# A patch embedding with relative-position attention and a small network: weights' first products, load order, instruction orders and the normalisation of attention changed

## The chip, the cores and the metric

The kernel runs on one core of one Trainium2 chip. Its time is measured in device microseconds for one execution. The engines that the text names are TensorE (PE, matrix products), VectorE (DVE), ScalarE (ACT), GpSimd (POOL) and the synchronisation engine (SP), which issues most of the DMA transfers. All five have an instruction stream of their own, work in the order in which it is written, and meet at semaphores.

## The reference, cut to what matters

Everything is 32-bit floating point. Sixteen images of 49 patches go through three parts.

```python
# part 1: tokens
h = _layernorm(patches, ln1_g, ln1_b)                 # 768 wide
h = _layernorm(einsum('bnd,ed->bne', h, W) + b, ln2_g, ln2_b)   # 192 wide
# part 2: 12 heads with relative positions; query = first normalisation of h
content = einsum('bind,bjnd->bnij', q + r_w_bias * SCALE, k)
pos = rel_shift_gather(einsum('bind,tnd->bnit', q + r_r_bias * SCALE, r_head))
attn_prob = softmax(content + pos, axis=-1)
attn_vec = einsum('bnij,bjnd->bind', attn_prob, v)
h = layernorm(query + attn_vec @ Wo + bo)
# part 3: 12 heads without positions, then a two-layer network with gelu;
# for half of the images three weighted narrower copies of both branches are summed
o = softmax(q @ k.T * scale) @ v ; x = x + o @ w_proj + b_proj
x = x + (gelu(norm(x) @ w1 + b1) @ w2 + b2)
```

In both softmaxes the kernel takes the probabilities without their division and divides the attended values by the row sums afterwards.

## The kernel before, in words

The 16 images are cut into four steps (`n` or `m`, 0 to 3) of two lanes (`w`, 0 and 1). A lane holds two images: 128 partitions, of which rows 0 to 48 and 64 to 112 are used. So each stage runs eight times, and attention sixteen times, as `a` = 0 is the attention with positions and `a` = 1 the one without.

The order on each engine is written out by hand as a list of calls at the end of that engine's block, for instance `transposes(0, 0, 0)`, `attend(0, 0, 0)`. All lanes and steps are interleaved there. Each call first waits on the semaphores of what it reads. Between the calls on TensorE stand calls of `stay_busy(w, bank, count)`: they multiply a block of the weights by itself, `count` times, into a bank whose content nobody reads.

Start: SP loads `wtok` (the embedding's weights), the transposed tiles `xT` of both lanes, the tiles `xt` of both lanes, and then the weights for positions and queries. TensorE computes the weights' mean and shift (`weight_mean` and `embedding_shift`, by `gain_product`), VectorE folds them into the weights, and the embedding of step 0 follows. The embedding of later steps (`embed_part`) needs a loaded `xT`; the variance of the patches is taken from `xt` on ScalarE (`front_squares`).

Positions: `front_scores` writes the raw position products, ScalarE and VectorE copy them to `raw`, SP stores them to memory (`store_scores`) and loads them again with shifted rows (`load_scores`), which turns relative into absolute positions.

Attention: VectorE adds scores and positions, takes the maximum per head and subtracts it (`softmax_front`); ScalarE takes the exponential (`exp_scores`) into `prob`; TensorE transposes six blocks (`transposes`); ScalarE or VectorE copies them to `probT` in two halves (`transposed_probs`); `attend` multiplies them with the values and, in six more products with the matrix `summing`, forms every head's row sum, spread over the 16 columns of the head. VectorE inverts the 96x196 sums and multiplies (`attended`), and `project` multiplies with `wo` or `wproj`.

Then come the normalisations: VectorE takes the moments, GpSimd adds the epsilon and takes the power -0.5 (`rsqrt`), and VectorE applies both (`twice_normalised`, `mlp_input`). The network runs in chunks: `fc1`, `gelu` on ScalarE, `fc2`.

SP's loads stand in one list too: a load that has to wait there keeps all later loads from being issued.

Of the kernel before, what the change touches and what calls it, by code (L numbers as in the profile page):

```python
# [10 lines left out]
P = 128  # L11
# [8 lines left out]
D = 192  # L20
# [34 lines left out]
def vit_tower(nc, x, x_t, w_tok, w_qc, w_qt, w_kt, w_v, r_kernel, pos_t, w_o, w_qkv, w_proj, w_fc1, w_fc2,  # L55
              rows, cols6, cols2, gumbel, ident_in, out):
    with ExitStack() as ctx:
        def sb(name, shape):
            return ctx.enter_context(nc.sbuf_tensor(name, shape, F32))
# [47 lines left out]
        zero = sb("zero", [P, 1])  # L107
        table_out = sb("table_out", [P, 32])
# [26 lines left out]
        inv = lane_sb("inv", [DC, 4 * TOK])  # L135
# [23 lines left out]
        summing = sb("summing", [P, 2 * DV])  # L159
# [19 lines left out]
        zeroed_a = sem("zeroed_a")  # L179
        setup_mm = sem("setup_mm")  # L180
# [32 lines left out]
        pT_mm = [lane_sem("pT_mm_a"), lane_sem("pT_mm_b")]  # L213
        pT_ready = [[lane_sem(f"pT_ready_{a}{h}") for h in range(2)] for a in "ab"]
        pv_mm = [lane_sem("pv_mm_a"), lane_sem("pv_mm_b")]
        avT_ready = [lane_sem("avT_ready_a"), lane_sem("avT_ready_b")]
# [92 lines left out]
        def _(sp):  # L309
# [50 lines left out]
            for w in lanes:  # L360
                load_xT(0, w)
            for w in lanes:
                load_x(0, w)
            for dst, src in ((rk, r_kernel), (post, pos_t)):
                sp.dma_start(dst[:], src).then_inc(keys_loaded, 16)
            sp.dma_start(wqt[:], w_qt).then_inc(rel_loaded, 16)
# [5 lines left out]
            for w in lanes:  # L372
                refill_xT(2, w)
# [3 lines left out]
            load_scores(0, 1)  # L377
            load_late()
            refill_x(1, 0)
            refill_x(1, 1)  # L380
            load_attention()
            load_network()
            refill_xT(3, 0)
            refill_xT(3, 1)
            refill_x(2, 0)
            refill_x(2, 1)
            refill_x(3, 0)
            refill_x(3, 1)
# [4 lines left out]
            store_scores(2, 0)  # L393
            store_scores(2, 1)
            load_scores(2, 0)
# [3 lines left out]
            load_scores(3, 0)  # L399
            load_scores(3, 1)  # L400
            store(0, 1)
            store(0, 0)
            store(1, 0)
            store(1, 1)
            store(2, 1)
            store(2, 0)
            store(3, 0)
            store(3, 1)
# [5 lines left out]
        def _(pool):  # L414
# [7 lines left out]
            for w in range(LANES):  # L422
                pool.memset(avT[w][:], 0.0)
                pool.memset(prob[w][:, :, :, TOK:ROW], 0.0)
            pool.memset(hid_all[:].rearrange("p j c (x t) -> p (j c x) t", t=ROW)[:, :, TOK:ROW],
# [64 lines left out]

            def once_normalised(n, w):
# [35 lines left out]
            rsqrt(0, 0, 0)  # L527
            rsqrt(0, 1, 0)
            rsqrt(0, 0, 1)
            rsqrt(0, 1, 1)  # L530
            rsqrt(0, 0, 2)
            rsqrt(0, 1, 2)
            hidden_shift(0, 1)
            query_bias(0, 0)
# [3 lines left out]
            patch_rsqrt(1, 0)  # L538
            patch_rsqrt(1, 1)
            rsqrt(1, 0, 1)  # L540
            rsqrt(1, 1, 1)
            front_h(1, 0)
            front_h(1, 1)
# [3 lines left out]
            front_query(1, 1)  # L547
            patch_rsqrt(2, 1)
            patch_rsqrt(2, 0)
            rsqrt(0, 0, 3)  # L550
            rsqrt(2, 1, 1)
            rsqrt(0, 1, 3)
            query_bias(1, 1)
            rsqrt_twice(0, 0, 4)
            rsqrt_twice(0, 1, 4)
            hidden_shift(1, 0)
            once_normalised(0, 1)
            rsqrt(2, 0, 1)
            hidden_bias(0, 1)
            front_h(2, 0)  # L560
            hidden_shift(1, 1)
            query_bias(1, 0)
            front_h(2, 1)
            rsqrt(2, 0, 2)
            once_normalised(0, 0)
            rsqrt(2, 1, 2)
            front_query(2, 0)
            front_query(2, 1)
            hidden_bias(0, 0)
            patch_rsqrt(3, 0)  # L570
            patch_rsqrt(3, 1)
            rsqrt(0, 0, 5)
            remainder(0, 0)
            rsqrt(3, 0, 1)
            rsqrt(0, 1, 5)
            remainder(0, 1)
            query_bias(2, 0)
            rsqrt(3, 1, 1)
            rsqrt(1, 0, 3)
# [1430 lines left out]
```

## Time and profile before

| | us |
|---|---|
| median of three runs | 213.36 (212.26 to 213.74) |
| the profiled execution, its own time | 213.15 |
| its span, first to last instruction | 211.4 |
| TensorE products (PE) busy | 192.7 |
| TensorE weight loads (PEld) busy | 163.7 |
| VectorE busy | 130.4 |
| ScalarE busy | 101.4 |
| GpSimd busy | 92.8 |

The durations of the text come from the profiled execution, whose time of 213.15 us is 0.21 below the median. A 32-bit product appears in the trace as two records on PE and two on PEld; a transposition as one. Products are pipelined, so that a group of records lasts less than the sum of its records, and an engine's busy time counts overlapping records once.

### The profile page before, as it was taken

To read this page: it belongs to the slowest core of one execution; us is meant where nothing else is said; L and a number is where in the kernel's file an instruction comes from. 1 tells how busy PE (TensorE), PEld (TensorE's weight loads), DVE (VectorE), ACT (ScalarE), POOL (GpSimd) and SP (SyncE) were. 2 spreads that over 40 slices of the span, in tenths; PEclk is the share of its full clock that TensorE was granted. 3 is DMA by queue.
4 is the path that set the end of the run, shared out by engine and by line. 5 is a ranking of instruction groups with operands and counts; after the bars stand their busy time and mean duration, and the time that the engine had idled before them with its cause. 6 is when DMAs were issued, how large, how long until landed. Compare 5 with 4: busy or idle time off the path is not lost.

```text
span 211.4 us, 6601 instructions
## 1 busy us (share of the span) xinstructions
PE 192.7 (91%) x2742; PEld 163.7 (77%) x2742; DVE 130.4 (62%) x300; ACT 101.4 (48%) x223; POOL 92.8 (44%) x189
## 2 busy tenths in 40 slices
PE   0999989938999899899989999999998999989994
PEld 0999769926778678678866977977788888879893
DVE  1287130486983779995549878766759874774301
ACT  6201441359635552574646475457763524652230
POOL 4036000689999986038994012692011076401300
PEclk9999999996999999999999999999999999999999
DMA  5898088994456000145000004610000000100101
GB/s 210 300 242 272 22 282 215 305 301 188 130 198 171 3 3 3 63 170 141 0 3 3 0 3 180 194 40 3 3 0 3 3 2 0 40 3 0 37 3 37
DMA packets 8512, 19.96 MB, mean 94 GB/s; under 512 B 1649, under 2 KB 3586, under 8 KB 8482
## 3 DMA queue, kind: packets, MB, share of 16 engines
q1 hardware_dynamic: 7794, 19.16, 28.4%
q8 instruction: 22, 0.36, 0.7%
q10 hardware_dynamic: 688, 0.38, 0.6%
q14 instruction: 8, 0.07, 0.1%
HBM read 14.81 MB, written 4.72 MB: 92 GB/s over the span
## 4 chain that ended last, share of the span: by engine, by line
PE 36%; DVE 8%; POOL 3%; issue 2%; ACT 1%; DVEq 0%; POOLq 0%
PE ps L1629 10%; PE ps L1611 8%; PE ps L1412 3%; PE ps L1545 3%; PE ps L1393 2%; DVE inv L1104 2%; PE ps L1558 2%; PE ps L1398 1%; DVE top L1051 1%; PE ps L1379 1%; PE ps L1514 1%; POOL h L462 1%; PE ps L1405 1%; PE ps L1364 1%; PE ps L1572 1%
## 5 line engine op out<-in xcount | busy, mean ns | idle before, releaser
L438 POOL TENSOR_TENSOR var_eps<-mv,norm_eps 128x1 f32<-128x1 f32 x34 | 7.4, 218 | 59.2 <-DVE mv L998 59.1
L793 ACT ACTIVATE hid<-ps,col 128x196 f32<-128x196 f32 x48 | 17.8, 423 | 25.8 <-PE ps L1611 25.7
L1611 PE MATMUL ps<-n2T,w 96*128 96x196 f32 (+2 forms) x120 | 25.4, 341 | 0.3 <-ACT n2T L694 0.3
L1104 DVE RECIPROCAL inv<-ps 96x196 f32<-96x196 f32 x16 | 22.0, 1372 | 4.8 <-PE ps L1398 4.6
L1611 PEld LDWEIGHTS ps<-n2T,w 96*128 96x128 f32 (+2 forms) x120 | 19.2, 186 | 3.4 <-issue 2.1
L439 POOL TENSOR_TENSOR rstd<-var_eps,minus_half 128x1 f32<-128x1 f32 x34 | 19.5, 572 | 2.7
L1629 PE MATMUL ps<-w_kept,hid 128*113 128x64 f32 (+2 forms) x144 | 20.3, 287 | 0.0
L1629 PEld LDWEIGHTS ps<-w_kept,hid 128*113 128x113 f32 x144 | 18.3, 178 | 1.3 <-issue 0.7
L687 ACT ACTIVATE prob<-sc 128x588 f32<-128x588 f32 x16 | 11.3, 705 | 16.0 <-DVE sc L1056 9.6
L1638 PE MATMUL ps<-wtok 128*128 128x128 f32 x126 | 18.6, 282 | 0.0
L1638 PEld LDWEIGHTS ps<-wtok 128*128 128x128 f32 x126 | 16.0, 191 | 2.4 <-issue 2.1
L1379 PE MATMUL ps<-ident,prob 113*128 113x113 f32 x96 | 12.9, 271 | 5.1 <-ACT prob L687 5.0
L1379 PEld LDWEIGHTS ps<-ident,prob 113*128 113x128 f32 x96 | 9.6, 143 | 7.3 <-ACT prob L687 6.7
L784 ACT ACT_TABLE_LOAD x11 | 14.1, 1283 | 0.2
L480 POOL TENSOR_TENSOR h_beta<-h,row 128x192 f32<-128x192 f32 x8 | 5.2, 657 | 17.4 <-DMA wo<-w_o_dram 17.4
L1545 PE MATMUL ps<-nT,wqkv 96*96 96x98 f32 x128 | 12.7, 251 | 0.0
L1545 PEld LDWEIGHTS ps<-nT,wqkv 96*96 96x96 f32 x128 | 11.6, 163 | 0.8
L488 POOL TENSOR_TENSOR qn_bo<-qn,row 128x192 f32<-128x192 f32 x8 | 4.7, 592 | 14.9 <-PE ps L1412 14.9
L1514 PE MATMUL ps<-qnT,wqk 49*64 49x196 f32 x96 | 10.3, 335 | 0.4 <-DVE v L1069 0.4
L1393 PEld LDWEIGHTS ps<-probT,v 128*32 128x32 f32 x384 | 6.9, 113 | 4.8 <-issue 4.5
L1393 PE MATMUL ps<-probT,v 128*32 128x49 f32 x384 | 9.1, 214 | 1.0 <-DVE probT L1076 1.0
L1076 DVE COPY probT<-ps 128x339 f32<-128x339 f32 x18 | 8.8, 503 | 1.8 <-PE ps L1379 1.8
(139 smaller groups left out, 418.5 us busy)
## 6 DMA issues: line engine op xcount, KB each, us to landing
raw_scores<-raw SPq DMA_DIRECT2D x8, 480.0 KB, 2.9
posS<-raw_scores SPq DMA_DIRECT2D x32, 116.1 KB, 2.9
xt<-x_dram SPq DMA_DIRECT2D x8, 384.0 KB, 7.4
xT_even<-x_t_dram SPq DMA_DIRECT2D x4, 384.0 KB, 6.8
xT_odd<-x_t_dram SPq DMA_DIRECT2D x4, 384.0 KB, 11.8
w<-w_fc_dram SPq DMA_DIRECT2D x2, 576.0 KB, 10.9
out_dram<-res SPq DMA_DIRECT2D x8, 96.0 KB, 1.7
wtok<-w_tok_dram SPq DMA_DIRECT2D x1, 576.0 KB, 4.0
```

What stands on the lines that cost most here:

```text
L439: pool.tensor_tensor(rstd[w][:, i, 0:1], var_eps[w][:, i, 0:1], minus_half[:, 0:1], ALU.pow).then_inc(done, 1)
L687: act.activation(dst, src, ACT.Exp).then_inc(prob_ready[a][w], 1)
L784: act.activation(table_out[:, tables[0]:tables[0] + 1], zero[:], function)
L793: last = act.activation(blocks(hid_all[:, j, i, :]), ps[w][:, bank, i * BOTH:(i + 1) * BOTH].rearrange("p (x t) -> p x t", t=TOK), ACT.Gel ...
L1104: link(dve.reciprocal(inv[w][:], ps[w][0:DC, B, 4 * TOK:8 * TOK]))
L1379: last = pe.transpose(ps[w][:, m // 3, (m % 3) * P:(m % 3) * P + ROWS], prob[w][0:ROWS, m, :, :].rearrange("p r t -> p (r t)"), ident[0:RO ...
L1393: pe.matmul(ps[w][part, B, first:first + TOK], vals[:, b, m, :], probT[w][:, m, b * ROW:b * ROW + TOK], start=True, stop=True)
L1514: last = pe.matmul(ps[Q_LANES[i]][r * ROW:(r + 1) * ROW, C, (m % 2) * BOTH:(m % 2 + 1) * BOTH], wqk[half, m, :], blocks(qnT_all[half, m // ...
L1545: last = pe.matmul(ps[w][0:DC, bank, c * 2 * TOK:(c + 1) * 2 * TOK], cols, tokens(nT, w, kc), start=(kc == 0), stop=(kc == 1))
L1611: last = pe.matmul(dst, w1[a:b, kc, cols], blocks(n2T_all[a:b, kc, :]), start=(opened and k == 0 and not (small and i > 0)), stop=(k == le ...
L1629: last = pe.matmul(ps[1][0:ROWS, D3, w * D:w * D + KEEP[v]], hid[w][:, j, i, 0:ROWS], weights[:, c + i, :], start=(j == 0 and i == 0 and w ...
L1638: pe.matmul(ps[w][:, bank, 0:P], wtok[:, 0, 0:P], wtok[:, 0, 0:P], start=True, stop=True)
```

## The change

1. TensorE multiplies a tile of zeros (`warm`) by itself seven times before it waits for the weights. VectorE clears the tile and the bank that the products go to; ScalarE then clears one bank less.
2. SP loads lane 0's `xT` and `xt` first, then the position weights, then lane 1's. The second `xt` of both lanes stands ahead of the first store of scores, and the second even `xT` behind the score loads.
3. `summing` and its six products are gone. VectorE sums the probabilities per head out of `prob` and inverts the 12 sums (`prob_sums`); ScalarE or VectorE writes each inverse 16 times side by side (`widen`); TensorE transposes the two halves (`spread_sums`); ScalarE or VectorE copies them (`spread_out`); VectorE multiplies (`attended`). The transposed inverses lie in bank A, where the first half of the transposed probabilities was and where `input_sum` writes next, so `spread_sums` waits for that half's copy, and `input_sum` for `spread_out`.
4. `values` on ScalarE copies each half's 64 partitions alone, into tiles that GpSimd clears once.
5. Six of the eight `mlp_input` go from VectorE to GpSimd, and three `n2_columns` from ScalarE to VectorE; the other calls are divided anew between ScalarE and VectorE in places.
6. The lists of all engines have a new order. TensorE's `stay_busy` products are 52 instead of 63.

The core of the diff:

```diff
             sp.dma_start(wtok[:], w_tok).then_inc(tok_loaded, 16)
-            for w in lanes:
-                load_xT(0, w)
-            for w in lanes:
-                load_x(0, w)
+            load_xT(0, 0)
+            load_x(0, 0)
             for dst, src in ((rk, r_kernel), (post, pos_t)):
                 sp.dma_start(dst[:], src).then_inc(keys_loaded, 16)
+            load_xT(0, 1)
+            load_x(0, 1)
...
             for w in lanes:
-                refill_xT(2, w)
+                refill_x(1, w)
             store_scores(0, 0)
             store_scores(0, 1)
             load_scores(0, 0)
             load_scores(0, 1)
+            refill_xT(2, 0)
+            refill_xT(2, 1)
             load_late()
-            refill_x(1, 0)
-            refill_x(1, 1)
             load_attention()
             load_network()
+            refill_xT(3, 1)
+            refill_x(2, 1)
             refill_xT(3, 0)
-            refill_xT(3, 1)
             refill_x(2, 0)
-            refill_x(2, 1)
+            refill_x(3, 1)
             refill_x(3, 0)
-            refill_x(3, 1)
...
+            def normalised(n, w, i, src, dst, twice=0):
+                pool.wait_ge(rstd_ready(i)[w], norm_count(n, i))
+                return pool.tensor_scalar(dst, src, mv[w][:, i, 0:1], rstd[w][:, i, twice:twice + 1],
+                                          ALU.subtract, ALU.mult)
...
+            def mlp_input(n, w):
+                if n > 0:
+                    pool.wait_ge(n2T_mm[w], n)
+                normalised(n, w, 5, f2[w][:], nr2[w][:]).then_inc(nr2_ready[w], 1)
...
+            def widen(n, w, a):
+                act.wait_ge(inv_ready[w], 2 * n + a + 1)
+                act.activation(wide[w][:], inv[w][:].unsqueeze(2).to_broadcast([P, HEADS, DV]), ACT.Copy).then_inc(wide_ready[w], 1)
+
+            def spread_out(n, w, a):
+                act.wait_ge(spread_mm[w], 2 * n + a + 1)
+                act.activation(spread[w][:, :, 0:ROWS], turned(ps[w][0:DC, A, 0:2 * P]),
+                               ACT.Copy).then_inc(spread_ready[w], 1)
...
             exp_scores(0, 1, 0)
-            transposed_probs(0, 0, 0, 0)
+            small_biases()
+            front_squares(2, 1)
+            transposed_probs(0, 1, 0, 1)
             small_projection()
-            transposed_probs(0, 1, 0, 1)
+            spread_out(0, 1, 0)
             front_squares(2, 0)
-            front_squares(2, 1)
             kept_weights(0)
+            kept_weights(1)
             front_queries(1, 1, C)
...
             dve.memset(zero[:], 0.0).then_inc(zeroed_v, 1)
+            dve.memset(warm[:], 0.0)
+            dve.memset(ps[1][:, D3, :], 0.0).then_inc(warm_ready, 1)
...
+            def prob_sums(n, w, a):
+
+                dve.wait_ge(prob_ready[a][w], n + 1)
+                link(dve.tensor_reduce(sums[w][:], prob[w][:, :, :, 0:TOK].rearrange("p m r t -> p (m r) t"), AX_X, ALU.add))
+                dve.reciprocal(inv[w][:], sums[w][:]).then_inc(inv_ready[w], 1)
+
             def attended(n, w, a):
-                dve.wait_ge(pv_mm[a][w], n + 1)
-                link(dve.reciprocal(inv[w][:], ps[w][0:DC, B, 4 * TOK:8 * TOK]))
+                dve.wait_ge(pv_mm[w], 2 * n + a + 1)
+                dve.wait_ge(spread_ready[w], 2 * n + a + 1)
                 dve.tensor_tensor(avT[w][:].rearrange("p c (b t) -> p (c b) t", b=2)[:, :, 0:TOK],
                                   ps[w][0:DC, B, 0:4 * TOK].rearrange("p (x t) -> p x t", t=TOK),
-                                  inv[w][:].rearrange("p (x t) -> p x t", t=TOK), ALU.mult).then_inc(avT_ready[a][w], 1)
+                                  spread[w][:].rearrange("p c (b t) -> p (c b) t", b=2)[:, :, 0:TOK],
+                                  ALU.mult).then_inc(avT_ready[w], 1)
...
-                for m in range(PAIRS):
-                    part = slice(m % 3 * 2 * DV, (m % 3 + 1) * 2 * DV)
-                    first = (4 + m // 3 * 2) * TOK
-                    last = pe.matmul(ps[w][part, B, first:first + 2 * TOK], summing[:], blocks(probT[w][:, m, :]),
-                                     start=True, stop=True)
-                last.then_inc(pv_mm[a][w], 1)
+                        last = pe.matmul(ps[w][part, B, first:first + TOK], vals[:, b, m, :],
+                                         probT[w][:, m, b * ROW:b * ROW + TOK], start=True, stop=True)
+                last.then_inc(pv_mm[w], 1)
+
+            def spread_sums(n, w, a):
+
+                pe.wait_ge(wide_ready[w], 2 * n + a + 1)
+                pe.wait_ge(pT_ready[a][0][w], n + 1)
+                for c in range(2):
+                    last = pe.transpose(ps[w][0:DC, A, c * P:c * P + ROWS],
+                                        wide[w][0:ROWS, c * PAIRS:(c + 1) * PAIRS, :].rearrange("p n d -> p (n d)"),
+                                        ident[0:ROWS, 0:ROWS])
+                last.then_inc(spread_mm[w], 1)
...
+            pe.wait_ge(warm_ready, 1)
+            for _ in range(7):
+                pe.matmul(ps[1][:, D3, 0:P], warm[:], warm[:], start=True, stop=True)
             pe.wait_ge(zeroed_a, 1)
             pe.wait_ge(tok_loaded, TOK_LOADED)
             pe.wait_ge(wtok_c_ready, 1)
             weight_mean()
             embedding_shift()
             first_embed(0)
+            positions()
             first_embed(1)
-            stay_busy(0, C, 4)
-            positions()
-            stay_busy(0, C, 3)
             position_weights()
+            content_weights()
             front_queries(0, 0, FRONT)
-            content_weights()
+            stay_busy(1, D3, 1)
+            front_scores(0, 0)
+            stay_busy(0, D3, 6)
             front_queries(0, 1, FRONT)
-            front_scores(0, 0)
-            stay_busy(0, D3, 5)
+            stay_busy(0, D3, 1)
             front_scores(0, 1)
...
             transposes(0, 0, 0)
             stay_busy(0, D3, 1)
             transposes(0, 1, 0)
+            stay_busy(0, D3, 8)
+            spread_sums(0, 1, 0)
+            spread_sums(0, 0, 0)
+            attend(0, 1, 0)
             attend(0, 0, 0)
             input_sum(0, 0)
...
```

## Rows read from the trace of the kernel before

**Rows 1.** The page: busy time of each engine, share of the span, instructions.

```profile
PE 192.7 (91%) x2742; PEld 163.7 (77%) x2742; DVE 130.4 (62%) x300; ACT 101.4 (48%) x223; POOL 92.8 (44%) x189
```

**Rows 2.** Busy time by stretch; then granted clock, DMA share, GB/s.

```profile
core 0: us, PE busy (x) PEld busy (x) DVE busy (x) ACT busy (x) POOL busy (x), PEclk, DMA share, GB/s
0.00:60.00 60.00, 49.47 (x617) 43.29 (x617) 29.82 (x94) 25.98 (x55) 26.80 (x63) 0.97 0.72 225
60.00:205.00 145.00, 139.93 (x2107) 117.40 (x2108) 99.99 (x206) 74.67 (x166) 66.05 (x127) 1.00 0.14 43
...
25.00:50.00 25.00, 20.26 (x304) 17.69 (x305) 9.63 (x19) 10.60 (x30) 10.26 (x20) 0.97 0.88 269
...
49.00:50.00 1.00, 1.00 (x32) 0.88 (x33) 0.59 (x2) 0.98 (x4) 0.92 (x2) 0.50 0.62 241
52.00:53.00 1.00, 1.00 (x38) 0.78 (x38) 0.97 (x2) 1.00 (x3) 1.00 (x2) 1.00 0.43 157
```

**Rows 3.** Timeline of PE at the start: start, duration, operation, records, idle before.

```profile
5.09 4.18 PE L1642 MATMUL ps<-wtok,gain_768th 128*128 128x192 f32 x12 [5.09 <-DVE gain_768th L968]
9.06 3.07 PE L1642 MATMUL ps<-wtok,col 128*128 128x192 f32 x12
11.96 4.10 PE L1428 MATMUL ps<-wtok_c,xT_even 128*128 128x193 f32 x24
```

**Rows 4.** Timeline of all engines, 25 to 56 us.

```profile
25.50 2.25 SPq L321 DMA_DIRECT2D raw_scores<-raw  x2
...
33.51 0.90 SPq L311 DMA_DIRECT2D xt<-x_dram  x2
...
39.56 0.94 ACT L708 ACTIVATE xt<-xt,emb_mm_odd 128x768 f32<-128x768 f32 x1 [3.12 <-DMA xt<-x_dram]
...
43.08 0.42 DVE L1150 SCALAR_TENSOR_TENSOR emb<-emb_mm_odd,rstd,tok_bias 128x192 f32<-128x192 f32 x1 [3.80 <-POOL rstd L455]
...
43.77 0.69 ACT L687 ACTIVATE prob<-sc 128x588 f32<-128x588 f32 x1
...
48.13 1.06 PE L1379 MATMUL ps<-ident,prob 113*128 113x113 f32 x6 [2.58 <-ACT prob L687]
...
48.31 1.93 ACT L757 ACTIVATE wproj_small<-wproj_large,gum_sum 64x64 f32<-64x64 f32 x6
...
52.32 1.25 ACT L757 ACTIVATE w_kept<-w,gum 128x1152 f32<-128x1152 f32 x1
...
55.74 1.03 PE L1483 MATMUL ps<-wrel,qnT 49*32 49x240 f32 x32
```

**Rows 5.** Instruction groups by line and form: busy us, mean ns, idle before.

```profile
L1104 DVE RECIPROCAL inv<-ps 96x196 f32<-96x196 f32 x16 | 22.0, 1372 | 4.8 <-PE ps L1398 4.6
L1051 DVE TENSOR_REDUCE top<-sc 128x12 f32<-128x588 f32 x8 | 6.1, 766 | 0.3
L471 POOL TENSOR_SCALAR qn<-h,mv,rstd 128x192 f32<-128x192 f32 x6 | 6.0, 1011 | 0.0
L1105 DVE TENSOR_TENSOR avT<-ps,inv 96x196 f32<-96x196 f32 x16 | 5.7, 358 | 0.6
L1011 DVE TENSOR_SCALAR nr<-f,mv,rstd 128x192 f32<-128x192 f32 x8 | 3.0, 370 | 1.6 <-POOL rstd L439 1.6
L713 ACT ACTIVATE qnT<-ps 113x226 f32<-113x226 f32 x7 | 2.4, 356 | 4.9 <-PE ps L1462 4.9
L979 DVE COPY wtok_mean<-ps 128x192 f32<-128x192 f32 x1 | 0.4, 357 | 3.8 <-PE ps L1642 3.8
L968 DVE TENSOR_SCALAR gain_768th<-col 128x6 f32<-128x6 f32 x1 | 0.2, 173 | 3.5 <-DMA wtok<-w_tok_dram 3.5
```

**Rows 6.** The chain that ended last: start, duration in PE's stream, line, records.

```profile
116.75 0.34 PE ps L1398 x12
...
121.08 0.91 PE ps L1638 x8
...
136.21 0.20 PE ps L1364 x2
```

**Rows 7.** VectorE's second normalisation: shortest, median and longest of eight, in ns.

```profile
L1011 DVE TENSOR_SCALAR nr<-h,mv,rstd x8: 379/389/636, 60.6 to 176.2; 128x192 f32<-128x192 f32 x8
```

## What was predicted, before the changed kernel was seen

> **What bounds the kernel now.** I read four views. First the engines' busy times: TensorE (PE) is busy 192.7 of 211.4 us, VectorE (DVE) 130.4, ScalarE (ACT) 101.4, GpSimd (POOL) 92.8 [rows 1]. The reader should see that only PE comes near the span. But the 63 filler products of `stay_busy`, two records each, are in that number, so 91% is not 91% of useful work.
>
> Second, the same split by stretch [rows 2]. Up to 60 us PE is idle for 60.00 - 49.47 = 10.5 us; from 60 to 205 us only for 145.00 - 139.93 = 5.1 us. So there are two problems: the front waits, the rest is a PE stream that gets shorter only if products or fillers leave it.
>
> Third, PE's timeline at the start [rows 3]. Its first product starts at 5.09 us, with the weights' arrival. The first 12 records take until 9.06, 0.33 us each; 24 records of the same width take 4.10 us from 11.96 on, 0.17 each. The first pace is half of the second, as 1.2 GHz is of 2.4. The change of pace lies near 10.9 us, about 5.8 us after PE began. The profile writes a granted clock of 1.00 in this stretch, so here the spacing tells and the clock column does not.
>
> Fourth, the timeline from 25 to 56 us [rows 4]. The first position scores are stored at 25.50. The second group of image tiles (`xt`) is issued at 33.51, behind them, and ACT squares it at 39.56 after 3.12 us of waiting for it. ACT works in order, so the exponential of the first softmax comes at 43.77, though its input was there before; DVE waited 3.80 us until 43.08 on the same squares. PE waits 2.58 us for the second exponential until 48.13 and then runs at a granted 0.50, 1.2 GHz, still at 49 to 50 us; it has 1.00, 2.4 GHz, again at 52 [rows 2].
>
> **The change, part by part.** The profiled execution took 213.15 us, 1.75 around its span of 211.4; the median of the three runs is 213.36. I sum from 213.15.
>
> *Early products.* Seven products of zeros start when two DVE memsets are done, near 1.7 us, and at half pace take 7 x 0.46 = 3.2 us, twice 0.91/4 [rows 6]. They end by 4.9, before the weights are there, so they cost nothing; if they ran over, each would cost 0.46. If the clock rises 5.8 us after the first product as before, it rises at 7.5: seven of the first 12 records go slowly, the rest and the next 12 fast, and the first embedding starts at 10.4 instead of 11.96 [rows 3]: 1.6 us. The bounds are 0 (zeros raise nothing) and 6.87 - 4.10 = 2.8 (all 24 fast). I take 1.6, the row's own delay moved.
>
> *Loads and first orders.* Lane 0 gets its tile first, and its query is no longer behind lane 1's chain. I follow PE, DVE and POOL by their row durations to a first store at 21 to 22.5 instead of 25.50. The second `xt` loads stand in SP's queue before the stores, so ACT squares at 32 to 33 and the first exponential comes near 38. That is 5 to 6 us, but not all is kept. SP now issues the second `xT` pair, 0.79 MB, behind the eight score loads, and then late, attention and network weights. From the second store on, 5.4 MB (tile shapes) stand before the end of lane 1's third `xt`. At 269 GB/s [rows 2] that is 20 us, so it lands near 45. On ACT its squares stand before a probability copy, the six scalings of `small_projection` (1.93 us) and the copy `spread_out`; then come lane 0's squares (0.94 and a read-out) and two `kept_weights` (1.25 for the larger) [rows 4] before the next queries. The second step's position scores then start on PE near 52.4 instead of 55.74 [rows 4]: 3.3 us, the clock's 1.6 included, since this DMA wait swallows what was gained earlier. Bounds: 0 if the load is some 3 us later, 5.5 if it is not in the way.
>
> *Attention.* Per head group it removes, 16 times, twelve records of `summing` on PE, 0.34 us in the stream [rows 6], and the DVE reciprocal of 96x196, 1.372 us [rows 5]. It adds on DVE a sum over 128x588 to 128x12, like the maximum of that shape, 0.766, and a reciprocal of 128x12. The last has no row: 12/196 of 1.372 is 0.08, an operation on six columns takes 0.173 [rows 5]; I take 0.2, the sum being nearer to fixed cost, with 0.06 and 1.37 as ends. Then a copy to 128x192 (0.357; nine on ACT, seven on DVE), two transpositions on PE (0.20, rows 6) and a copy of 96x226 (0.356, rows 5; six on ACT, ten on DVE). The multiplication stays, 0.358. DVE: -22.0 + 16 x 0.97 + 7 x 0.36 + 10 x 0.40 = 0, and nine probability copies move from DVE to ACT, which has room. After 60 us there are 14 of the 16: PE loses 14 x 0.34 = 4.8 and gains 14 x 0.20 = 2.8, net 2.0. After the exponential the new branch takes 0.97 + 0.36 + 0.20 + 0.36, about 1.9 to 2.3 us with hops, beside the transposed probabilities' own path, where before 1.37 us followed the last product. In most places PE has 1.4 to 2.2 us of other work between the two, so I count no wait; without that cover each costs up to 1 us.
>
> *Fillers and orders.* 63 products become 52; from 60 us on, 31 become 19. At 0.91/4 = 0.23 each [rows 6] that is 2.6 us, if nothing new waits there; if the waits stay, 0.
>
> *Six `mlp_input` on POOL.* Each takes about 1.01 instead of 0.370 [rows 5], 0.64 more on the way to the network block, less one hop. PE has other heads' work there; I count 0, at most 6 x 0.64 = 3.8. Four more memsets on POOL and a narrower clearing on ACT lie under the first loads: 0. The last image's columns now go on ACT and DVE at once, below 0.5; not counted.
>
> Sum: 3.3 + 2.0 + 2.6 = 7.9 us; 213.15 - 7.9 = **205.2 us**.
>
> **A rule against it.** Seven of the widening copies are DVE copies inside SBUF. In one of eight rows a DVE scaling `nr` took 636 ns instead of 389 [rows 7] while POOL worked without a gap: 0.25 us. Seven such delays are 1.8 us, mostly under cover, so I add none. The Trainium skill, "SBUF — State Buffer", section "Who interferes with whom", says that such a DVE copy and a GpSimd instruction exclude each other for the whole of an instruction. The row agrees that there is a delay, not that it is a whole one.
>
> **The rivals.**
> - *Forecast, 0.60*: front and stream both gain.
> - *One of them gains, 0.22*: the third `xt` holds ACT longer, or fillers only turn into idle. Without the front 213.15 - 4.6 = 208.6, without the stream 209.9. For it: ACT waited 3.12 us for exactly such a load [rows 4]. Against: 5.1 idle us after 60 show few waits [rows 2].
> - *The new branch becomes PE's wait, 0.10, slower*: `spread_sums` stands in PE's order and waits for the widened inverse and the first probability copy; attention, the projections and all behind it wait too. It decides from 7.9/16 = 0.5 us per head group; with sum and inverse uncovered, 0.97, it is 213.15 - 7.9 + 15.5 = 220.8. For it: PE's 2.58 us wait for an exponential [rows 4], and DVE, which now sums in the middle of its order. Against: the reciprocal that is gone was longer.
> - *No real change, 0.05*: fillers stood where PE has to wait, the front's gain is given back to the later weights, and the clock's 1.6 are left: 211.6.
> - *Whole-instruction exclusion, 0.03*: seven widening copies each wait for a POOL instruction of 1.01 [rows 5], all on the path: 205.2 + 7 = 212.2. It is the rule above of the Trainium skill, taken in full.
>
> **How the numbers follow.** Within 1% of 213.36 is 211.2 to 215.5, about what a measurement tells from no change. Faster: 0.60 + 0.22 = 0.82; same: 0.05 + 0.03 = 0.08; slower 0.10. The lower end takes the clock's upper bound (1.2 more), half of the idle after 60 (2.5) and 1 of the front's bound: 200.5. The upper end holds the single gains: 210.5. Outside are the last three cases and little more.
>
> **What would show it.** Right: the first 24 weight records end near 10.4 us; first score store at 21 to 22.5; second step's position scores near 52.4; a DVE sum of 0.77 and a reciprocal near 0.2; PE idle after 60 us (to the last 6 us) about 5. Wrong: the first products still at half pace to 11 us; the third `xt` landing after 48; transpositions of the inverse preceded by idle of 0.5 us and more; DVE or ACT busy without gaps in the later stretch.

## The result, and the profile after

The changed kernel takes 208.1 us (median, 206.7 to 209.1) beside 213.25 for the one before in the same runs: a ratio of 0.975, interval 0.971 to 0.979. Where executions of one kernel differ by more than 1.5%, the medians and ratios in this document take the shorter ones alone. The changed kernel's profiled execution took 207.8, its span 206.0, which is 5.4 less than 211.4. The first rows are the page's busy times, as in [rows 1].

```profile
PE 190.1 (92%) x2574; PEld 161.4 (78%) x2574; DVE 128.0 (62%) x328; ACT 103.8 (50%) x235; POOL 99.8 (48%) x199
```

The busy time by stretch answers to [rows 2].

```profile
0.00:60.00 60.00, 50.98 (x613) 45.21 (x613) 30.70 (x96) 25.61 (x54) 28.05 (x66) 0.94 0.73 225
60.00:199.60 139.60, 135.75 (x1943) 113.09 (x1944) 96.64 (x230) 77.50 (x180) 71.77 (x134) 1.00 0.14 45
48.00:49.00 1.00, 0.00 (x0) 0.00 (x0) 0.00 (x0) 1.00 (x4) 1.00 (x2) 0.50 0.22 82
52.00:53.00 1.00, 1.00 (x4) 0.98 (x4) 0.01 (x1) 1.00 (x2) 0.00 (x0) 0.50 0.00 0
```

After 60 us TensorE is busy for 135.75 us instead of 139.93 and idle for 3.85 instead of 5.07: 5.4 us are gained there. In the front nothing is. The next rows are TensorE's timeline at the start and around the second step [rows 3, 4].

```profile
1.66 3.36 PE L1795 MATMUL ps<-warm 128*128 128x128 f32 x14 [1.66 <-DVE ps L1016]
4.98 3.02 PE L1751 MATMUL ps<-wtok,gain_768th 128*128 128x192 f32 x12
7.84 2.11 PE L1751 MATMUL ps<-wtok,col 128*128 128x192 f32 x12
9.79 2.13 PE L1537 MATMUL ps<-wtok_c,xT_even 128*128 128x193 f32 x12
...
44.71 0.79 PE L1506 MATMUL ps<-ident,wide 113*96 113x113 f32 x4 [0.94 <-DVE probT L1133]
49.22 1.53 PE L1497 MATMUL ps<-probT,v 128*32 128x49 f32 x48 [3.72 <-ACT probT L681]
...
55.76 1.04 PE L1592 MATMUL ps<-wrel,qnT 49*32 49x240 f32 x32 [0.17 <-DVE qnT L1146]
```

The first embedding starts 2.2 us earlier than before (9.79, not 11.96). The position scores of the second step start at 55.76; before it was 55.74 [rows 4]. In between TensorE waits 3.72 us for a probability copy, and at 52 us it still has a granted 0.50, 1.2 GHz. ACT's timeline says what the copy waited for.

```profile
36.84 0.71 ACT L727 ACTIVATE prob<-sc 128x588 f32<-128x588 f32 x1 [2.29 <-DVE sc L1113]
40.42 0.70 ACT L727 ACTIVATE prob<-sc 128x588 f32<-128x588 f32 x1 [0.80 <-DVE sc L1113]
...
47.71 0.93 ACT L748 ACTIVATE xt<-xt,emb_mm_even 128x768 f32<-128x768 f32 x1 [5.10 <-DMA xt<-x_dram]
...
48.64 0.43 ACT L681 ACTIVATE probT<-ps 128x339 f32<-128x339 f32 x1
```

The first exponential comes 6.9 us earlier than before [rows 4]. Then ACT, in order, waits 5.10 us for the third group of tiles (`xt`), with the copy behind it. SP's queue issued that load as follows (start, duration of the issue).

```profile
21.54 3.57 SPq L329 DMA_DIRECT2D raw_scores<-raw  x2
...
32.77 1.82 SPq L364 DMA_DIRECT2D w<-w_fc_dram  x2
34.63 0.46 SPq L322 DMA_DIRECT2D xT_odd<-x_t_dram  x1
35.14 0.49 SPq L319 DMA_DIRECT2D xt<-x_dram  x1
35.67 0.64 SPq L322 DMA_DIRECT2D xT_odd<-x_t_dram  x1
36.35 12.74 SPq L319 DMA_DIRECT2D xt<-x_dram  x2
```

The new way to the sums costs what its groups show (busy, mean ns; then idle before).

```profile
L1169 DVE TENSOR_REDUCE sums<-prob 128x12 f32<-128x588 f32 x16 | 12.1, 753 | 1.2 <-ACT prob L727 1.0
L1170 DVE RECIPROCAL inv<-sums 128x12 f32<-128x12 f32 x16 | 3.6, 228 | 0.5
L1182 DVE COPY wide<-inv 128x192 f32<-128x192 f32 x7 | 1.7, 245 | 0.0
L686 ACT ACTIVATE wide<-inv 128x192 f32<-128x192 f32 x9 | 3.2, 358 | 2.3 <-DVE inv L1170 2.3
L1175 DVE TENSOR_TENSOR avT<-ps,spread 96x196 f32<-96x196 f32 x16 | 5.5, 347 | 5.9 <-PE ps L1497 5.3
```

### The profile page after: what moved, and what is told of

Same layout as the page of the kernel before. It is cut to its first block, busy times and chain, and to the rows that moved or that the text cites. A ratio compares the mean times of both kernels' runs of the same rounds, so it can differ in the third digit from the quotient of the medians.

```text
span 206.0 us, 6347 instructions
## 1 busy us (share of the span) xinstructions
PE 190.1 (92%) x2574; PEld 161.4 (78%) x2574; DVE 128.0 (62%) x328; ACT 103.8 (50%) x235; POOL 99.8 (48%) x199
## 4 chain that ended last, share of the span: by engine, by line
PE 56%; POOL 15%; DMA 7%; DVE 7%; ACT 4%; issue 4%; SPq 3%; DVEq 0%; POOLq 0%
PE ps L1720 11%; PE ps L1738 8%; DMA xt<-x_dram 6%; PE ps L1521 5%; PE ps L1654 4%; PE ps L1497 3%; PE ps L1592 3%; POOL rstd L449 3%; PE ps L1751 2%; PE ps L1623 2%; PE ps L1483 2%; PE ps L1667 2%; PE ps L1537 2%; PE ps L1514 2%; PE ps L1795 2%
## 5 line engine op out<-in xcount | busy, mean ns | idle before, releaser
L448 POOL TENSOR_TENSOR var_eps<-mv,norm_eps 128x1 f32<-128x1 f32 x34 | 6.6, 193 | 58.2 <-DVE mv L1055 58.0
L1747 PE MATMUL ps<-wtok 128*128 128x128 f32 x104 | 15.1, 282 | 0.0
L1747 PEld LDWEIGHTS ps<-wtok 128*128 128x128 f32 x104 | 13.0, 191 | 1.9 <-issue 1.8
L1483 PE MATMUL ps<-ident,prob 113*128 113x113 f32 x96 | 12.6, 267 | 1.9 <-ACT prob L727 1.9
L1169 DVE TENSOR_REDUCE sums<-prob 128x12 f32<-128x588 f32 x16 | 12.1, 753 | 1.2 <-ACT prob L727 1.0
L1654 PE MATMUL ps<-nT,wqkv 96*96 96x98 f32 x128 | 12.6, 251 | 0.0
L681 ACT ACTIVATE probT<-ps 128x339 f32<-128x339 f32 x23 | 9.6, 454 | 4.9 <-PE ps L1483 4.8
L1623 PE MATMUL ps<-qnT,wqk 49*64 49x196 f32 x96 | 10.4, 335 | 0.3 <-DVE v L1126 0.3
L1537 PE MATMUL ps<-wtok_c,xT_odd 128*128 128x193 f32 x48 | 9.0, 332 | 0.4 <-ACT raw L760 0.4
L1175 DVE TENSOR_TENSOR avT<-ps,spread 96x196 f32<-96x196 f32 x16 | 5.5, 347 | 5.9 <-PE ps L1497 5.3
```

What stands on the lines that cost most here:

```text
L1169: link(dve.tensor_reduce(sums[w][:], prob[w][:, :, :, 0:TOK].rearrange("p m r t -> p (m r) t"), AX_X, ALU.add))
L1483: last = pe.transpose(ps[w][:, m // 3, (m % 3) * P:(m % 3) * P + ROWS], prob[w][0:ROWS, m, :, :].rearrange("p r t -> p (r t)"), ident[0:RO ...
L1537: last = pe.matmul(ps[w][:, bank, 0:D + 1], src[w][:, c, :], wtok_c[:, c, :], start=(c == 0), stop=(c == KC - 1))
L1623: last = pe.matmul(ps[Q_LANES[i]][r * ROW:(r + 1) * ROW, C, (m % 2) * BOTH:(m % 2 + 1) * BOTH], wqk[half, m, :], blocks(qnT_all[half, m // ...
L1654: last = pe.matmul(ps[w][0:DC, bank, c * 2 * TOK:(c + 1) * 2 * TOK], cols, tokens(nT, w, kc), start=(kc == 0), stop=(kc == 1))
L1747: pe.matmul(ps[w][:, bank, 0:P], wtok[:, 0, 0:P], wtok[:, 0, 0:P], start=True, stop=True)
```

## The experiments

**Where the front's gain went: five runs.** Theory 1 says that the third tile's load, through ACT's order, holds the attention products. The rival is another chain, on GpSimd, that sets the time of the next step anyway.

*The copy ahead of the squares.* ACT's list alone:

```diff
-            front_squares(2, 1)
             transposed_probs(0, 1, 0, 1)
             small_projection()
             spread_out(0, 1, 0)
+            front_squares(2, 1)
```

> The changed kernel with one call moved on ScalarE: the squares of lane 1's third xt come behind the copy of the transposed probabilities, small_projection and spread_out, no longer ahead of them. Theory 1 (the load of that xt, through ScalarE's order, holds the whole front): the copy comes near 43 us instead of 48.64, TensorE does not idle 3.7 us before the first attended values and keeps its clock; the queries of step 1 then wait for lane 0's third xt and two kept_weights, so the position scores of step 1 start near 53.5 to 54 instead of 55.76. Time 206.0 to 206.8, ratio to the kernel before 0.966 to 0.970. Theory 2 (GpSimd holds the front and its stretch from 56 to 85 us gives nothing back): no change from 208.1, ratio 0.973 to 0.978.

205.7 us, ratio 0.965 (0.962 to 0.969). TensorE's timeline:

```profile
45.52 0.79 PE L1506 MATMUL ps<-ident,wide 113*96 113x113 f32 x4 [0.94 <-DVE probT L1133]
46.24 0.89 PE L1497 MATMUL ps<-probT,v 128*32 128x49 f32 x48
...
53.60 1.84 PE L1592 MATMUL ps<-wrel,qnT 49*32 49x240 f32 x32 [1.33 <-ACT qnT L753]
```

The 3.72 us before the attention products are gone. The position scores come 2.2 us earlier, the end 2.4 by the medians (1.3 between the two profiled executions, 207.8 and 206.5).

*The third tiles ahead of the network's weights.* SP's list alone:

```diff
-            load_network()
-            refill_xT(3, 1)
             refill_x(2, 1)
-            refill_xT(3, 0)
             refill_x(2, 0)
+            load_network()
+            refill_xT(3, 1)
+            refill_xT(3, 0)
```

> The changed kernel with one thing moved in SP's list: both lanes' third xt are loaded ahead of the two network weights and of the last two xT, 1.2 MB and 0.4 MB earlier. Theory 1: the xt lands near 43 instead of 47.7, the copy on ScalarE comes near 44.5, TensorE's idle stretch before the attended values shrinks from 3.7 us below 1, the position scores of step 1 start near 52 to 53; 204.6 to 206.5, ratio 0.959 to 0.968. Theory 2: 208, ratio 0.973 to 0.978. A third way: the network weights, now later, hold kept_weights on ScalarE beyond 50 us and hand the wait on, then 207 to 208 with a wait of ScalarE on the weights.

204.6 us, ratio 0.961 (0.957 to 0.965). ACT and TensorE:

```profile
43.56 0.94 ACT L748 ACTIVATE xt<-xt,emb_mm_even 128x768 f32<-128x768 f32 x1 [0.68 <-DMA xt<-x_dram]
```

```profile
44.90 0.79 PE L1506 MATMUL ps<-ident,wide 113*96 113x113 f32 x4 [2.04 <-DVE probT L1133]
45.62 1.16 PE L1497 MATMUL ps<-probT,v 128*32 128x49 f32 x48
...
53.10 1.04 PE L1592 MATMUL ps<-wrel,qnT 49*32 49x240 f32 x32
```

The tile is squared 4.1 us earlier, and the position scores start 2.7 us earlier. Theory 1 stands: two edits that share nothing but this wait each bring 2.4 to 3.5 us.

*Both together.*

> The changed kernel with both earlier remedies: the third tile's loads ahead of the network's weights, and on ACT its squares behind the probability copy. Theory 1 (both take away one and the same wait): the same as the loads alone, 204 to 204.8 us, the attended values near 45.5. Rival (two waits in a row, each worth its own): the two gains of 2.4 and 3.5 us add up, 202.2.

204.3 us, ratio 0.958 (0.954 to 0.962), where the load alone has 0.961: one wait, not two. Behind the earlier load ACT's new order had little left to give, 0.3 us, while the earlier load still brings 1.4 in ACT's new order (205.7 to 204.3).

*The zero products*, first taken out of the changed kernel, then put alone into the kernel before.

```diff
             pe.wait_ge(warm_ready, 1)
-            for _ in range(7):
-                pe.matmul(ps[1][:, D3, 0:P], warm[:], warm[:], start=True, stop=True)
```

> The changed kernel without the seven products of zeros. If the 2.2 us that the first embedding gained (9.79 against 11.96) reach the end, this is 2 us slower, 210, ratio 0.983 to 0.987. By theory 1 the front waits for DMA transfers that do not depend on them, so they are swallowed: 208.1 and no more than 0.5 beside it, ratio 0.972 to 0.978, the first embedding at 12 us again and the attended values still after 47.7 us.

208.1 us, ratio 0.978 (0.975 to 0.982) beside the changed kernel's 0.975. Without them the 24 weight records end late, and yet the position scores start only 0.3 us later:

```profile
4.92 4.18 PE L1751 MATMUL ps<-wtok,gain_768th 128*128 128x192 f32 x12 [4.92 <-ACT ps L666]
8.89 2.71 PE L1751 MATMUL ps<-wtok,col 128*128 128x192 f32 x12
11.44 2.13 PE L1537 MATMUL ps<-wtok_c,xT_even 128*128 128x193 f32 x12
...
56.09 1.04 PE L1592 MATMUL ps<-wrel,qnT 49*32 49x240 f32 x32 [0.17 <-DVE qnT L1146]
```

> The kernel before with one part of the change alone: the seven zero products at the start (and the narrower clearing that they need). In the changed kernel the same products brought the first embedding forward by 2.2 us and were worth nothing in the end, because a load held ACT later. Theory 1 (in the kernel before the second tile's load is issued only behind the scores' stores, which TensorE releases, so an earlier start moves the load too): 211 to 211.8 us, the first store near 23.5 instead of 25.50, position scores of the second step near 54. Rival (SP's queue and the bytes in it set the arrival, whatever TensorE does): 213.1, the second tile still squared at 39.5. No theory expects more than 2.2 us.

212.2 us, ratio 0.994 (0.991 to 0.998), between the two expectations. In the old order the earlier start moves the second tile's load too: it is issued at 31.99 instead of 33.51, and the position scores come at 53.73 instead of 55.74. So 1.65 us at the first embedding (11.44 and 9.79) become 0.3 behind the changed kernel's load, while in the kernel before 2.0 us at the position scores become 1.0 (medians) to 1.2 (ratio) at the end. The traced execution, 211.1 us, keeps all 2.0; the executions of this version scatter from 210.7 to 213.6, so what becomes of the rest stays open.

**What the fallen clock costs.** In the version with the tiles first, TensorE idles 2.04 us ahead of the transpositions, and the microsecond from 50 to 51 has a granted clock of 0.50.

```profile
50.00:51.00 1.00, 1.00 (x5) 0.98 (x4) 0.74 (x3) 1.00 (x2) 0.92 (x3) 0.50 0.91 350
```

Nine more fillers cover that idle time.

```diff
-            stay_busy(0, D3, 8)
+            stay_busy(0, D3, 17)
             spread_sums(0, 1, 0)
```

> The changed kernel with the third tile's loads ahead of the network's weights, and 17 fillers instead of 8 ahead of the first transposition of the widened inverse, where TensorE idled 2.04 us and was then granted 0.50 until 53. Theory (the fallen clock costs what the half-rate work there takes longer): the clock stays at 1.00 from 44.9 on, transpositions near 0.40 instead of 0.79 and the first 48 attention products near 0.9 instead of 1.16, position scores of the second step at 51 to 52 instead of 53.1, 203 to 204 us. Rival (ACT, with its 1.44 us wait for the network's weights, and DVE set the time of the position scores, not TensorE's pace): the clock stays up but the position scores stay at 53 and the time at 204.3 to 204.8. Slower than 205 if the fillers push the transposition back.

204.3 us, ratio 0.958 (0.954 to 0.961). The clock stays up:

```profile
50.00:51.00 1.00, 0.46 (x4) 0.28 (x4) 0.93 (x4) 0.95 (x2) 0.95 (x2) 1.00 0.73 294
```

```profile
45.91 0.55 PE L1506 MATMUL ps<-ident,wide 113*96 113x113 f32 x4
46.39 0.90 PE L1497 MATMUL ps<-probT,v 128*32 128x49 f32 x48
...
50.84 0.45 PE L1571 MATMUL ps<-ident,qn 113*113 113x113 f32 x2 [0.54 <-POOL qn L481]
...
51.84 1.04 PE L1592 MATMUL ps<-wrel,qnT 49*32 49x240 f32 x32
```

The position scores come 1.3 us earlier (51.84), as the theory has it, but the time is the rival's: the spans differ by 0.6 (202.1 and 202.7) and the medians by 0.3, within the intervals. TensorE now waits 0.54 us for GpSimd on the way.

That the nine fillers held the clock up isn't shown by this pair of traces. The version without them has a mean granted clock of 0.983 in its traced execution (204.5 us), but of 0.998 to 1.000 in its three others (204.1 to 205.8), so the fall of the clock in the trace isn't what its time comes from. And the version with both edits, without the nine, idles as long and keeps its clock:

```profile
45.22 0.79 PE L1506 MATMUL ps<-ident,wide 113*96 113x113 f32 x4 [2.05 <-DVE probT L1133]
```

```profile
50.00:51.00 1.00, 0.54 (x4) 0.29 (x3) 0.86 (x3) 1.00 (x1) 1.00 (x3) 1.00 0.82 326
```

Its position scores come at 52.19. What the nine do show is a steadier clock: all six executions with them have a mean of 0.999 or 1.000, the five of the version with both edits 0.983 to 1.000. The version with the nine and the one with both edits are the fastest measured.

**What the new sums are worth.** First the old sums in the new orders: the products with `summing` and the inverse of 96x196 are back, and the calls of the new way are gone.

```diff
+                link(dve.reciprocal(inv[w][:], ps[w][0:DC, B, 4 * TOK:8 * TOK]))
...
-            prob_sums(0, 0, 0)
-            widen(0, 0, 0)
-            spread_out(0, 0, 0)
-            spread_sums(0, 0, 0)
```

> The changed kernel, its orders and loads, with the sums of before: six products with summing in attend and a reciprocal of 96x196 in attended; prob_sums, widen, spread_sums and spread_out are left out. TensorE gets 16 x 0.14 = 2.2 us of work more, VectorE about nothing, ScalarE and the two hops less; each attention has 1.4 us of reciprocal behind its last product again. If only TensorE's stream counts: 2 us slower, 210.1, ratio 0.983 to 0.988. If the shorter way from the attended values to the projection is what the change is worth: 3 to 6 us slower, 211 to 214, ratio 0.99 to 1.003. If the new branch costs as much as it saves: 208, ratio 0.973 to 0.978.

222.6 us (222.0 to 229.8 in all four executions), ratio 1.045 (1.041 to 1.048): 14.5 us more than the changed kernel, far outside all three expectations. The position scores of the second step are 2.8 us later than there (58.52). After 60 us TensorE is idle for 153.70 - 141.53 = 12.2 us, 8.3 more than in the changed kernel:

```profile
60.00:213.70 153.70, 141.53 (x2135) 116.75 (x2128) 100.52 (x205) 75.43 (x169) 73.41 (x139) 1.00 0.14 44
```

```profile
PE ps L1480 <- DVE avT L1163: 6.7, 11, 1.1
```

```profile
L1162 DVE RECIPROCAL inv<-ps 96x196 f32<-96x196 f32 x16 | 21.9, 1371 | 13.7 <-PE ps L1456 13.5
```

The middle row is a line of the waits after 60 us (us in total, times, longest). So 6.7 of the idle microseconds are eleven waits of the projection for the attended values, which come behind the old inverse of 1.37 us (in the kernel before one wait of 0.5 us): the new orders leave too little work between the attention products and the projection to cover it. The rest of the idle time is in smaller waits.

Then the new sums in the old orders, with their loads: sums and inverse on VectorE ahead of the probability copies, the transposition ahead of the attention products. All the new copies are VectorE's here, where the changed kernel gives part of them to ScalarE.

```diff
+            prob_sums(1, 0, 0)
             transposed_probs(1, 0, 0, 1)
+            widen(1, 0, 0)
...
+            spread_sums(1, 0, 0)
             attend(1, 0, 0)
```

> The kernel before, its loads and orders kept, with the new way to the sums alone: DVE sums each head's probabilities and inverts, TensorE turns the widened inverse ahead of attention's products, all new copies on DVE; the input's sum stands behind the attention products. The changed kernel's orders with the old sums were 16 us slower than the changed kernel, so orders and sums belong together or the new sums are worth much by themselves. Theory (the shorter way behind the last product is what counts, 1.37 us less from the last product to the projection, 14 groups, and 0.14 us less on TensorE in each): 205 to 210 us. Rival A (only the stream of TensorE counts: 14 x 0.14): 211. Rival B (the sums stand ahead of the probability copies in DVE's order and hold attention up by 1 us per group where nothing else covers it): 215 to 222, with TensorE waiting for probT and wide after 60 us.

227.1 us in the profiled execution, 14 more than before, and 227.1 to 243.0 in all four: more than any of the three expected. TensorE waits for the widened inverse, as rival B has it, and for the exponential. Its waits, over the whole execution:

```profile
PE ps L1469 <- DVE wide L1122: 6.7, 4, 2.1
PE ps L1446 <- ACT prob L693: 5.6, 5, 2.6
...
PE ps L1477 <- DVE spread L1126: 4.1, 5, 1.6
```

The same sums later in both lists, behind the copies and behind the attention products:

```diff
-            prob_sums(1, 0, 0)
             transposed_probs(1, 0, 0, 1)
+            prob_sums(1, 0, 0)
             widen(1, 0, 0)
...
-            spread_sums(1, 0, 0)
             attend(1, 0, 0)
+            spread_sums(1, 0, 0)
```

> The kernel before with the new sums alone, as in the earlier run of them (its profiled execution 227.1 us), but placed later in the same orders: DVE sums and widens behind the probability copies, TensorE turns the inverse behind the attention products, and the input's sum stands directly ahead of the projection. Theory (their place in the two orders costs, not the work): most of the 14 us come back, 211 to 216. Rival (the work itself is too long for the old orders: sum, inverse, widening, transposition and copy are 1.9 us between the probabilities and the projection, where the old order leaves room for 1.37 behind the products): 218 or more, with TensorE waiting for avT or spread.

218.7 to 227.7 us in four executions, 224.3 in the traced one. Only the lowest time of each of these two kernels is compared: 227.1 and 218.7. By these, place accounts for 8.4 of the 14 us; even so the new sums alone are some 5 us slower than the kernel before. That is the rival's 218 or more, but not its sign: the trace's longest waits are for the exponential (6.6 us) and the widened inverse (4.1). With one execution each, and a granted clock of 0.97 after 60 us in both traces (before: 1.00), the 14 and the 5 are rough. That there is no better place in the old orders, or a better division between VectorE and ScalarE, isn't shown.

**Six normalisations back on VectorE.**

```diff
             rsqrt(0, 1, 5)
-            mlp_input(0, 1)
```

> The changed kernel with the six moved normalisations (mlp_input) back on DVE. In the changed kernel one of them ended a chain on POOL: TensorE waited 0.39 us at 84.7 for it, the only such wait after 60 us. Theory (the prediction's: the move costs and gives nothing on the path): within 0.7 us of the changed kernel's 208.1. Rival A (POOL's chain holds the stream in hidden places, at most 6 x 0.64): down to 204.3. Rival B (DVE, in order, now waits for POOL's rstd in front of each, which is why they were moved): slower, 209 to 212.

208.2 us, ratio 0.975 (0.972 to 0.979): no difference from the changed kernel. After 60 us TensorE waits 1.2 us for normalisations by VectorE, where the changed kernel waits 0.3 for VectorE's and 0.4 for GpSimd's.

**The fillers.** Twelve put back into the changed kernel; some write into a bank that is in use, so that the outputs change.

```diff
+            stay_busy(0, D3, 3)
             second_scores(0, 1)
...
+            stay_busy(1, D3, 4)
             front_queries(2, 1, C)
...
+            stay_busy(1, D3, 5)
             project_first(1, 1)
```

> The changed kernel with 12 of the dropped fillers put back near where they stood: 3 ahead of second_scores(0, 1), 4 ahead of front_queries(2, 1), 5 ahead of project_first(1, 1). Theory (the prediction's term: a filler in a stream without idle costs its whole 0.23 us): 12 x 0.23 = 2.8 us more than the changed kernel, 210.9. Rival (they only fill places where TensorE would wait): the same as the changed kernel, 208.1.

209.6 us, ratio 0.984 (0.979 to 0.989) beside 0.975: 1.5 us by the medians, 2.0 by the ratios, between the theory's 2.8 and nothing. After 60 us, to the same 6.4 us before the end as above, TensorE is busy for 137.92 us, 2.17 more than in the changed kernel, or 0.18 for each filler, and idle for 3.38, 0.47 less:

```profile
60.00:201.30 141.30, 137.92 (x1967) 115.58 (x1966) 96.76 (x230) 77.22 (x179) 71.13 (x134) 1.00 0.14 44
```

Then nine others taken out of the version with 17 fillers:

```diff
             project_second(0, 1)
-            stay_busy(0, D3, 9)
             transposes(1, 0, 0)
```

> The version with the third tile's loads first and 17 fillers (204.3 us), without the nine fillers ahead of the first transposition of the next step's probabilities, which take 2.17 us at 75 us and are followed by 0.26 us of waiting for the exponential. It asks what a filler is worth where TensorE has nothing else to do. Theory (there they only fill a wait: taking them out gives nothing, and TensorE, idle for 2.4 us, is granted 0.50 for some us as after the idle of 2.04 us at 43): the transposition starts at the same time, then work at half pace, 204.3 to 206.5. Rival (the prediction's price, 0.23 each on the path): 202.2.

205.1 us, ratio 0.962 (0.959 to 0.964) where that version has 0.958 (0.954 to 0.961): nothing gained. The first row is of the version with the fillers, the second without them:

```profile
77.40 0.80 PE L1483 MATMUL ps<-ident,prob 113*128 113x113 f32 x6 [0.26 <-ACT prob L727]
```

```profile
77.84 0.80 PE L1483 MATMUL ps<-ident,prob 113*128 113x113 f32 x6 [2.27 <-ACT prob L727]
```

Both start 3.09 us after the projection ahead of them (74.31 and 74.75): the fillers' 2.17 us lay under the wait for the exponential. The traced execution took 213.1 us, and in it the granted clock is 0.50 from 80 to 99 us. The other six took 203.9 to 205.8 at a mean clock of 0.983 to 1.000, and the one at 1.000 took 203.9, no more than the version with the fillers (203.9 to 204.8).

## Why the prediction was right, and where it was wrong

The time, 208.1, lies in the range, whose upper end was drawn to hold a single gain; the sum itself, 205.2, is 2.9 us short. The forecast of its text doesn't hold: both parts were to gain, and one did. It is the first rival, "One of them gains", whose time "without the front" was 208.6.

**Loads and first orders** is the step that failed. Its links held up to the exponentials: first store at 21.54 (21 to 22.5), second tiles squared from 31.46 (32 to 33), first exponential at 36.84 (near 38). Then the third tile was there at 47.7, not "near 45", and the position scores at 55.76, not "near 52.4": its lower bound, 0 "if the load is some 3 us later", came true. I counted 5.4 MB ahead of the load at 269 GB/s. The rate was right; these are the stretches from the end of the stores' issue on (the last two columns: share of the DMA engines, GB/s).

```profile
25.00:30.00 5.00, 4.65 (x51) 3.79 (x47) 1.56 (x3) 1.01 (x2) 0.00 (x0) 1.00 0.85 246
30.00:35.00 5.00, 5.00 (x122) 4.72 (x121) 1.43 (x4) 2.82 (x7) 1.11 (x4) 1.00 0.91 259
35.00:40.00 5.00, 5.00 (x35) 4.86 (x34) 4.79 (x9) 1.37 (x3) 3.17 (x8) 1.00 1.04 265
40.00:45.00 5.00, 2.95 (x25) 2.58 (x24) 4.24 (x12) 2.19 (x7) 4.68 (x9) 1.00 1.01 241
45.00:48.00 3.00, 0.46 (x3) 0.17 (x2) 0.93 (x3) 0.29 (x1) 2.68 (x7) 0.94 0.92 368
```

Until 47.7 that is 5 x (246 + 259 + 265 + 241) + 2.7 x 368 = 6,050 KB, some 0.65 MB more than I counted. SP issued two more tiles of 0.39 MB each right behind this load (35.67 and 36.35 above). The trace has the load landing 12.6 us after its issue, at 47.7, and these two 12.9 and 13.2 us after theirs, at 48.6 and 49.6; only some 0.2 MB moved between 47.7 and 49.6 (82 GB/s from 48 to 49), so most of their 0.79 MB had moved while the load was under way. The version with the tiles first agrees: 3.85 MB stand there from the second store to the tile's end, and some 4.65 MB had moved when it was squared at 43.56, with the other lane's tile and the network's weights issued right behind it. A run without the loads behind wasn't made. The second miss is the price of the wait: TensorE idled 3.72 us and then ran at 1.2 GHz to 54 us. The three runs that remove the wait put the position scores at 52.2 to 53.6, within 1.2 us of my 52.4; with the nine fillers they came at 51.84.

**Early products**: right at the start (9.79, I said 10.4; of the 2.2 us gained 1.65 are the zeros', as the run without them shows, and I said 1.6), and swallowed as the step says of "this DMA wait": 0.3 us at the position scores. In the kernel before they are worth 1.0 to 1.2 us.

**Attention and fillers**: 4.6 us forecast for the stream after 60 us, 5.4 measured, 4.2 from less work (135.75 beside 139.93) and 1.2 from less idle. The sizes were near: sum 0.753 (0.766), inverse 0.228 (0.2), widening 0.245 and 0.358 (0.357). The fillers were over-sized: 1.5 to 2.0 us for twelve, not 2.8 (twelve at 0.91/4 are 2.7, not the 2.6 of my sum), as each adds 0.18 us of busy time and part of that replaces idle. If the twelve make 2.17 of the 4.2 us less work, the new sums and the rest make 2.0, as forecast. And the structure was wrong: I added the new sums and the orders as if each stood alone. The old sums in the new orders lose 14.5 us, the new sums in the old orders, in two placements, 5 to 14. "I count no wait" held after 60 us but for one wait of 0.78 us at 121.87, for a probability copy; my sign of being wrong, a transposition of the inverse behind 0.5 us of idle, came there and at 44.71 (0.94, above), without the loss that it was to stand for. The third rival, "The new branch becomes PE's wait", priced at 0.97 per head group, has its likeness in the old orders: 14 us over 16 groups are 0.87 each in the first placement, but 5 us are 0.3 in the second, so the nearness of 0.87 is chance.

**Six `mlp_input`**: 0 forecast and measured. **Whole-instruction exclusion**: DVE's widening took 245 ns on average and 252 at most, less than the 0.357 taken for it without any delay. One copy ran from 41.61 for 0.24 us inside a GpSimd scaling that the trace puts from 40.95 to 42.04. The rule of the Trainium skill ("SBUF — State Buffer", "Who interferes with whom") has no visible price here; its rival didn't come. I read [rows 7] too narrowly: in the kernel before three of the eight scalings are slow (0.63 to 0.64 us, at 61.88, 100.97 and 138.65), not one.

## What to carry to other kernels

Estimate a load's arrival from the bytes under way with it, those issued right behind it included (here 6.05 MB, not 5.4); put the load that an in-order engine waits for ahead of the weights that nobody needs yet, and keep short copies that others need ahead of an instruction that waits for such a load. An order written out by hand and the latency that it was made for belong together: price neither alone. A filler costs its duration at most where the next instruction is ready, and nothing where TensorE would wait. Look at the granted clock of every execution before taking that of the traced one for the kernel's.

## What the runs showed of the hardware

Whether some 2 us of idle on TensorE are followed by the lower clock differs between executions. The version with the tiles first idled 2.04 us and was then granted 0.50 in its traced execution, but its three other executions have a mean granted clock of 0.998 to 1.000; the version with both edits idled 2.05 us and stayed at 1.00. The changed kernel, which idled 3.72 us, has 0.981 to 0.984 in all four executions. With 17 fillers in place of eight ahead of the transpositions all six executions have 0.999 or 1.000, and the time is that of the version with both edits, 204.3 us.

The inverse on VectorE goes by columns only in part: 228 ns for 128x12 from SBUF and 1,371 for 96x196 from PSUM, which by an estimate from these two points is 153 ns and 6.2 per column. A DVE copy of 128x192 took 0.24 us while a GpSimd scaling was running on both sides of it.
